# Adapter B's float32 products written as three products of split parts

## What was changed

B's rows and the ranks are split into high and low parts: ScalarE copies to float32r, then GpSimd subtracts for the rows (between its first and second conversion of gate and up weights) and VectorE for the ranks (behind both masks). Each float32 product becomes three float32r products: high by high, low rows by high ranks, high rows by low ranks. TensorE's `cond_low(2)` moves from ahead of the ranks' products to behind them.

```diff
 (GpSimd)
             make_ratios()
-            for m in range(PREPARED):
+            gate_up_weights(0)
+            for g in range(LG):
+                pool.wait_ge(b_hi_made, g + 1)
+                pool.tensor_tensor(b_lo[:, g, :], b_in[:, g, :], b_hi[:, g, :].bitcast(F32), ALU.subtract
+                                   ).then_inc(b_lo_made, 1)
+            for m in range(1, PREPARED):
                 gate_up_weights(m)
 (ScalarE)
+            act.wait_ge(b_loaded, 16 * LG)
+            for g in range(LG):
+                act.activation(b_hi[:, g, :], b_in[:, g, :], ACT.Copy).then_inc(b_hi_made, 1)
+            for g in range(LG):
+                tokens = slice(g * LN, (g + 1) * LN)
+                act.wait_ge(ranks_made, g + 1)
+                act.activation(ranks_hi[:, tokens], ranks[:, tokens], ACT.Copy).then_inc(ranks_hi_made, 1)
             act.wait_ge(columns_loaded, 16)
 (VectorE)
+            def ranks_low(g):
+                tokens = slice(g * LN, (g + 1) * LN)
+                dve.wait_ge(ranks_hi_made, g + 1)
+                dve.tensor_tensor(ranks_lo[:, tokens], ranks[:, tokens], ranks_hi[:, tokens].bitcast(F32), ALU.subtract
+                                  ).then_inc(ranks_lo_made, 1)
...
             ranks_masked(0)
             sum_gate_up(2)
             ranks_masked(1)
+            ranks_low(0)
+            ranks_low(1)
 (TensorE)
             cond_high(3)
-            cond_low(2)
...
                 mm.then_inc(ranks_filled, 1)
+            cond_low(2)
             cond_low(3)
 
             def adapters_up(j):
                 for g in range(LG):
                     tokens = slice(g * LN, (g + 1) * LN)
-                    pe.wait_ge(ranks_made, g + 1)
-                    mm = pe.matmul(down_ps[:, j, tokens], b_in[:, g, j * P:(j + 1) * P], ranks[:, tokens],
-                                   start=False, stop=(g == LG - 1))
+                    part = slice(j * P, (j + 1) * P)
+                    pe.wait_ge(ranks_hi_made, g + 1)
+                    pe.matmul(down_ps[:, j, tokens], b_hi[:, g, part], ranks_hi[:, tokens], start=False, stop=False)
+                    pe.wait_ge(b_lo_made, g + 1)
+                    pe.matmul(down_ps[:, j, tokens], b_lo[:, g, part], ranks_hi[:, tokens], start=False, stop=False)
+                    pe.wait_ge(ranks_lo_made, g + 1)
+                    mm = pe.matmul(down_ps[:, j, tokens], b_hi[:, g, part], ranks_lo[:, tokens], start=False,
+                                   stop=(g == LG - 1))
                 mm.then_inc(cond_filled, 1)
 
-            pe.wait_ge(b_loaded, 16 * LG)
             for j in range(KT - 1):
                 adapters_up(j)
```

More of the change, by code:

```diff
@@ L114, in adaln_ffn @@
         ranks = sb("ranks", [P, TOKENS])
+        b_hi = sb("b_hi", [P, LG, D], F32R)
+        b_lo = sb("b_lo", [P, LG, D], F32R)
+        ranks_hi = sb("ranks_hi", [P, TOKENS], F32R)
+        ranks_lo = sb("ranks_lo", [P, TOKENS], F32R)
         q_gu_sb = sb("q_gu_sb", [P, GU_BYTES // 4], U32)
@@ L184, in adaln_ffn @@
         a_turned, a_made = sem("a_turned"), sem("a_made")
+        b_hi_made, b_lo_made = sem("b_hi_made"), sem("b_lo_made")
         ranks_filled, ranks_made = sem("ranks_filled"), sem("ranks_made")
+        ranks_hi_made, ranks_lo_made = sem("ranks_hi_made"), sem("ranks_lo_made")
         cond_filled, y_hi_made, y_lo_made = sem("cond_filled"), sem("y_hi_made"), sem("y_lo_made")
```

## The program it belongs to

```python
def cond(x, adapter_mapping, W, b, lora_As, lora_Bs):
    base_out = jnp.einsum('bti,oi->bto', x, W) + b
    A = lora_As[adapter_mapping]
    Bm = lora_Bs[adapter_mapping]
    lora_h = jnp.einsum('bti,bir->btr', x, A)
    lora_out = jnp.einsum('btr,bro->bto', lora_h, Bm)
    return base_out + lora_out * SCALING          # SCALING = 2

def ffn(x, ...):
    w_gu = _dequant(qweight_gu, qzeros_gu, scales_gu, g_idx_gu)      # 512 x 2752
    inter = jnp.einsum('bsh,hf->bsf', x, w_gu)
    gate, up = (inter[..., :INTER], inter[..., INTER:])
    h = jax.nn.silu(gate) * up
    w_d = _dequant(qweight_down, qzeros_down, scales_down, g_idx_down)  # 1376 x 512
    return jnp.einsum('bsf,fh->bsh', h, w_d)

result = x + ffn(cond(x, ...), ...)
```

## The kernel as it stood

| | |
|---|---|
| time, median of 3 runs | 102.34 us (102.34 to 102.67) |
| profiled execution | 102.5 us, span 100.7 us |
| busy, share of the span | PE 85%, VectorE (DVE) 76%, ScalarE (ACT) 57%, GpSimd (POOL) 44% |
| granted TensorE clock, mean of each core | 0.98 to 0.99 |
| adapter B's products (PE L807) | 16 matmul records of 390 ns |

### Its profile

One profiled execution on the slowest core, in us unless ns is written; L12 is line 12 of the kernel. 1 busy time (PEld: TensorE's weight loads), 2 busy tenths in 40 slices (PEclk: granted clock), 3 DMA queues, 4 the chain that ended last, 5 costly groups with the idle time before them and its releaser, 6 DMA issues.

```text
span 100.7 us, 1207 instructions; the slowest of 8 cores (99.5 to 100.7 us)
## 1 busy us (share of the span) xinstructions
PE 85.1 (85%) x354; PEld 65.2 (65%) x354; DVE 76.4 (76%) x144; ACT 57.1 (57%) x90; POOL 43.6 (43%) x54
## 2 busy tenths in 40 slices
PE   0049999997899899999899799999999999999400
PEld 0037888784778567678585687887878877678200
DVE  0250988499388899999999998989999688895800
ACT  0543636000477646759689486977878696783000
POOL 1087060170400076767647358484755545291000
PEclk9999999999999999999999999999999999999995
DMA  0889999397970000000000000000000000000460
GB/s 24 224 225 342 280 295 261 92 165 199 269 198 2 3 0 0 0 0 0 3 0 0 0 7 0 0 0 0 0 0 3 0 7 0 0 0 7 157 249 24
DMA packets 4282, 7.64 MB, mean 76 GB/s; under 512 B 848, under 2 KB 1840, under 8 KB 4272
## 3 DMA queue, kind: packets, MB, share of 16 engines
q1 hardware_dynamic: 3088, 5.35, 19.5%
q10 hardware_dynamic: 864, 1.12, 3.8%
q0 software_dynamic: 320, 1.05, 3.5%
HBM read 6.46 MB, written 1.05 MB: 75 GB/s over the span
## 4 chain that ended last, share of the span: by engine, by line
PE 48%; DVE 21%; DMA 13%; issue 6%; SPq 4%; DVEq 0%
PE psum L829 16%; PE psum L832 15%; DMA q_gu_sb<-q_gu 13%; PE psum L846 7%; PE psum L854 7%; PE psum L807 3%; DVE h_in L653 3%; DVE x_in L697 3%; DVE gu_sum L591 2%; DVE q_gu_sb L575 2%; DVE psum L644 2%; DVE q_d_sb L581 2%; SPq L273 2%; DVE z_d_sb L536 1%; SPq L247 1%
## 5 line engine op out<-in xcount | busy, mean ns | idle before, releaser
L829 PE MATMUL psum<-y_hi,gu_w 128*128 128x512 f32 (+1 forms) x88 | 36.1, 411 | 1.8 <-DVE psum L644 1.1
L832 PE MATMUL psum<-y_lo,gu_w 128*128 128x512 f32 (+1 forms) x88 | 34.6, 393 | 0.0
L644 DVE TENSOR_SCALAR psum<-psum,ratios 128x512 f32<-128x512 f32 (+1 forms) x33 | 24.7, 757 | 3.3 <-PE psum L832 3.3
L420 ACT ACTIVATE psum<-psum,ratios 128x512 f32<-128x512 f32 (+1 forms) x33 | 21.7, 663 | 7.4 <-PE psum L832 7.2
L321 POOL TENSOR_SCALAR gu_w<-gu_sum 128x1024 fp32r<-128x1024 uint8 (+1 forms) x11 | 11.4, 1033 | 26.7 <-DVE gu_sum L591 26.7
L829 PEld LDWEIGHTS psum<-y_hi,gu_w 128*128 128x128 f32 (+1 forms) x88 | 16.3, 185 | 9.3 <-DVE psum L644 3.3
L433 ACT ACTIVATE psum<-psum,ratios 128x512 f32<-128x512 f32 x30 | 18.2, 659 | 2.7 <-PE psum L854 2.7
L832 PEld LDWEIGHTS psum<-y_lo,gu_w 128*128 128x128 f32 (+1 forms) x88 | 16.3, 186 | 3.5
L846 PE MATMUL psum<-x_hi,d_w 128*128 128x512 f32 (+1 forms) x44 | 17.3, 397 | 0.0
L854 PE MATMUL psum<-x_lo,d_w 128*128 128x512 f32 (+1 forms) x44 | 17.2, 396 | 0.0
L353 POOL TENSOR_TENSOR x_lo<-h_in,x_hi 128x512 fp32r<-128x512 f32 x10 | 13.1, 1312 | 0.8
(11 more groups left out here) (56 smaller groups left out, 85.2 us busy)
## 6 DMA issues: line engine op xcount, KB each, us to landing
x_in<-xT SPq DMA_DIRECT2D x4, 256.0 KB, 3.0
wc_in<-wcT ACTq DMA_DIRECT2D x4, 256.0 KB, 6.3
outT<-x_in SPq DMA_DIRECT2D x4, 256.0 KB, 3.0
q_gu_sb<-q_gu SPq DMA_DIRECT2D x4, 192.0 KB, 8.4
q_gu_sb<-q_gu SPq DMA_DIRECT2D x2, 304.0 KB, 6.7
q_d_sb<-q_d SPq DMA_DIRECT2D x2, 224.0 KB, 4.9
zw_gu<-z_gu SPq DMA_DIRECT2D x1, 256.0 KB, 12.1
zw_gu<-z_gu SPq DMA_DIRECT2D x1, 240.0 KB, 5.9
```

The source lines that it names most:

```text
L420: act.activation(gu_ps[0:n, bank, :], gu_ps[0:n, bank, :], ACT.Copy, scale=r_gu[0:n, m, 0, g:g + 1]).then_inc(gu_passed[bank], 1)
L644: dve.tensor_scalar(gu_ps[0:n, bank, :], gu_ps[0:n, bank, :], r_gu[0:n, m, 1, g:g + 1], None, ALU.mult).then_inc(gu_passed[bank], 1)
L829: pe.matmul(out, w, y_hi[:, g, :], start=(g == 0), stop=False, skip_group_check=(g > 0))
L832: pe.matmul(out, w, y_lo[:, g, :], start=False, stop=True, skip_group_check=(g > 0)).then_inc(gu_filled[bank], 1)
```

## Measured

The kernel now needs 4.6% more time.

The changed kernel takes 107.34 us (median of 4 runs, 107.0 to 109.6) beside 102.5 us for the kernel before on the same chip (4 runs). The ratio is 1.0457, with a 95% interval of 1.0412 to 1.0502: slower, by some 4.7 us. The forecast was 103.6 us with a range up to 105.0. In the run of 109.6 us two cores of one die had a mean clock of 0.83, and the ratio leaves it out.

What follows compares the result with a forecast made beforehand. TensorE was taken as saturated after the front, with VectorE's masks setting when it leaves adapter B. From 102.34 us, 0.4 saved on products, 0.5 lost to the ranks' chain and 1.2 to later masks gave 103.6 us, range 102.1 to 105.0.

Steps and rivals of the forecast that it cites:

- this mechanism: GpSimd's row subtractions, 20.9 to 24.5 us, hold VectorE's unpacking: two further waits of 0.7 to 1.1 us delay both masks.
- its sum: Forecast time: 102.34 - 0.4 for products + 0.5 for the ranks' chain + 1.2 for later masks = 103.6 us.
- Its strongest way to a faster kernel: GpSimd does not stop VectorE, 24 new matmuls take 2.4 us at 0.1 each, most of the chain hidden: 101.8 us.
- a plain shift: TensorE is saturated after the kernel's front, so a shift of its leaving adapter B reaches the end almost in full.
- The chain of the ranks: Behind the second mask, ScalarE copy and VectorE subtraction add about 0.9 us, partly hidden by earlier products: 0.5 us lost.
- The gain that was used up: Adapter B on TensorE: 16 float32 halves take 3.3 us, 24 new matmuls at 0.12 us take 2.9: 0.4 us saved.
- one of the two figures it was set between: The new matmuls' 0.12 us was estimated between transposes spaced at 0.13 us (128 columns) and half of 0.23 us.
- the move of the third block of low weight products: On TensorE, moving low weight products behind the ranks helps nothing, as VectorE, not the ranks' matmuls, is last.

## Review

### Why the prediction was right about the direction and wrong about the size

**The main cause is GpSimd's two subtractions of B's rows.** They overlap VectorE's unpacking of zeros ahead of the masks of the ranks. Three VectorE operations of the changed kernel last 1.30, 1.27 and 1.15 us, and each ends 0.15 to 0.3 us behind the GpSimd instruction beside it; in the kernel before they took 0.27, 1.02 (beside a conversion there too) and 0.43. They grew by 2.00 us, and the second mask, on which TensorE waits, starts 2.06 us later (27.12 instead of 25.06). Added alone to the kernel before, with their results unused, the subtractions and the ScalarE copies that they read took it to 105.36 us (3.2% slower), part of it through the clock. Taken out of the changed kernel while TensorE's clock was held up, with ScalarE writing a second copy in their place, they gave 2.3 us back (105.37 to 103.09; 2.6 by the ratios to before). The prediction named this mechanism and put it at 1.2 to 2 us, but its sum took the lower end. Its strongest way to a faster kernel, that the subtractions would not stop VectorE, did not happen. The Trainium skill states a rule on its page "SBUF — State Buffer", section "Who interferes with whom": VectorE in its modes that use two ports contends with GpSimd for one pair of ports, whoever issues first has the pair for its whole instruction, and the other waits fully. By that rule, the trace agrees: GpSimd's pair of subtractions ends at 23.70 us and its next conversion at 24.95, the VectorE operations that they hold end at 23.85 and 25.24. What the runs show is the overlap and its price; that the ports are the reason is the page's account.

**The step that was missing: TensorE's clock.** The prediction treated TensorE's idle time as a plain shift and gave the clock no term. In the changed kernel TensorE stands idle up to 3.18 us, and then, behind two products, waits another 0.87 for the first low ranks, and from about 27 to 33.7 us the granted clock is 0.5 instead of 1.00. The adapter products then stand 0.21 us apart instead of 0.12 and the gate products 0.43 instead of 0.23. With twelve useless products in the pause the clock stayed at 1.00 through this stretch on every core and the time fell from 107.34 to 105.37 us (1.0457 to 1.0335 as ratios to before). So the pause costs its own length and then 1.2 to 2.0 us more. With the subtractions alone added to the kernel before, four cores kept the clock and four lost it, and the way from the second mask to the first gate product was 2.55 us on the former and 3.8 to 4.2 on the latter. The clock is not the whole miss: held up, it left the kernel at 105.37 us, still above the range's upper end of 105.0. The clock row of the profile before, at full rate in every slice but the last, was no promise for a kernel with a longer pause. That idle TensorE runs throttled and that activity releases the throttle is also what the Trainium skill says on its page "TensorE: Matmul & The Clock Gate", section "What's actually happening"; the trace agrees, with 1.00 until just ahead of the pause's end, 0.50 behind it and 1.00 again after 6.8 us of nearly unbroken products.

**The chain of the ranks: right in kind, half its size.** A ScalarE copy and a VectorE subtraction behind the second mask were priced at 0.5 us of loss. With the rows on ScalarE and the clock held, leaving the low ranks out gave 0.66 us (103.09 to 102.43). The copy costs on its own: before, TensorE took up the second group 0.47 us after the second mask had started (25.06 to 25.53); with the copy between them and no low ranks, 0.93 us after it (24.80 to 25.73). That is 0.46 us more, and the two together come to 1.1 us. Of the pair of low-rank subtractions, 1.48 us long together, one takes about 1.06 us (1.48 less the 0.42 of a mask of the same size). It falls beside GpSimd's third weight conversion, which was not in the sum; that the conversion is what stretches it was not tested.

**The gain that was used up.** The prediction expected 24 split products at 0.12 us to save 0.4 us over 16 halves of plain float32 products at 0.205. The pace of 0.12 us came true at the full clock, with some luck: one of the two figures it was set between, 0.13 us for the transposes, was misread, as their starts stand 0.11 us apart. From the second group's first product to the first gate product pass 1.89 us (25.73 to 27.62) instead of 2.08 (25.53 to 27.61), so 0.19 us of the saving is there at that point, and the copy's 0.46 us more than use it up. Without low ranks and with the clock held up the kernel takes 102.43 us beside 102.17 before (ratio 1.0029, 1.0008 to 1.005).

The parts read from the slowest cores, up to the first gate product, are 2.06 us for the later mask, 1.56 for the half clock, 0.74 for the low ranks and 0.27 for the copy less the saving, together the 4.63 us by which that product is late. In kernel time they are 2.3 to 2.6 us, 1.2 to 2.0, 0.66 and 0.26, from runs that take one part away after the other; their sum near the measured 4.7 to 4.8 is no separate proof, as each run is a step on the way down. What was not tried: the subtractions of the rows at another place in GpSimd's list, and the move of the third block of low weight products by itself, which is contained in the last 0.26 us.

### What to carry to other kernels

Work put on an idle GpSimd isn't free where VectorE is on the critical path and works from SBUF to SBUF: expect a VectorE operation that starts while a GpSimd instruction runs to last until that one ends (here two instructions of 1.33 us put VectorE back by 2.06 us), and look for an engine that does not do this. ScalarE was idle here for 7 us, and with the low rows written there the second mask stood at 25.21 us, but it wrote a copy and not the difference; whether it can form the low rows at that price is not shown. And where a change lengthens a pause of TensorE to a few microseconds, price the pause twice: its length, and the products behind it at half clock; filling the pause with useless products tells the two apart in one run. Replacing a float32 product by three shorter ones saves kernel time only if what splits the operands is not the last thing to arrive.

### What the runs showed of the hardware that was not expected

The clock does not need one long pause to fall. In the changed kernel with its low rows written by ScalarE it fell on three of eight cores, after pauses of at most 0.86 and 1.17 us and on one core of only 0.36 and 1.17, with two products between them; the other five cores, running the same program, kept it. In the kernel before with only the subtractions and their copies added, it fell on a core after a pause of 1.71 us and not on another after one of 2.02 us, and of two cores with the same pause of 1.91 us one lost it and one did not, so the length of the pause by itself does not decide it. In the changed kernel the stretch at half clock lasted 3.4 us on four cores and 6.8 on the other four. A like pause can thus cost one core nothing and another more than 1 us on the way to its first gate product, and the time of the kernel follows the slowest core.
